# Second attention: the weights of the heads applied to the value products, not to the probabilities

## The chip, the cores and the metric

One core of one Trainium2 chip runs the whole program. The metric is the device time of one execution in microseconds; the kernel before takes 2165.64 us, the median of three runs (2165.51 to 2166.29).

## The reference, cut to what matters

The program is four blocks on `x` (32 sequences of 128 tokens with 128 channels), each a conditioning part followed by a feed-forward part. The change lies in the conditioning part of the last block, an attention with 16 heads of 8 channels:

```python
Q, K, V = (proj(Wq, bq), proj(Wk, bk), proj(Wv, bv))        # 32 x 16 heads x 128 x 8
lam = LAMBDA_MAX * jnp.exp(-ALPHA * u_prev.reshape(Bb))
use_sparse = lam >= SPARSE_THRESHOLD
scores = jnp.einsum('bhqd,bhkd->bhqk', Q, K) * scale
bias = lam[:, None, None, None] * prior_bias[None, None]
dense_out = jnp.einsum('bhqk,bhkd->bhqd', jax.nn.softmax(scores + bias, axis=-1), V)
...
out = jnp.where(use_sparse[:, None, None, None], sparse_out, dense_out)
return out.transpose(0, 2, 1, 3).reshape(Bb, Ss, Dd) @ Wo.T + bo
```

The sparse branch is a softmax over 32 listed keys of each token. The kernel puts both branches into one softmax by a plane of biases on the scores, and multiplies each sequence's probabilities by a factor of that sequence. Behind the attention stands a mixture of eight experts (`_L3_ffn_ref`), whose router takes two experts for each token.

## The kernel before

`attention` is called twice, for the first block (`first`) and for the last; the second call is meant here. It runs eight rounds `r` of four sequences (512 tokens). A round has 16 tiles `n`: tile n is one sequence (n // 4) with four heads, 128 tokens by 4 x 128 scores. The five engines each have a program of their own, written out by hand in the order of issue; semaphores, named by what they count, order them among each other. Within a round the programs go through eight steps `p`, of two tiles each, and are skewed against each other so that several tiles are under way.

A tile's way: TensorE puts the bias plane and the scores into a bank (`scores` L1310, `products` L1316); VectorE takes the negative maxima (`maxima` L1600); ScalarE writes the exponentials to `probs` with their sums (`exponentials` L1487); VectorE takes the reciprocals of the sums and multiplies them by the sequence's factor (`reciprocals` L1607, L1610); GpSimd multiplies the tile's probabilities by them (`normalise` L1758); TensorE turns the tile (`turn` L1330); VectorE evacuates it (`evacuate` L1615); TensorE multiplies it by the values into bank 6 (`weighted` L1344). In step p TensorE turns tiles 2p and 2p + 1, makes the scores of tiles 2p + 6 and 2p + 7 (from step 5 on those of the next round), and makes the value products of the two tiles before. The last pair's products (`gather`) come in step 0 of the next round.

One bank, `misc`, serves everything else on TensorE, at one matmul group a step, each waiting until the one before has been read: `project` (L1279, queries in step 0 and keys in step 1 of the round to come, from the tokens that VectorE's `load`, L1588, copies into `xg`), `third` (L1292, its values), `project_out` (L1360, step 3), and the router's work on the round before: `route` (L1244), `turn_tokens` (L1251), and in step 0 `rank` (L1146 to L1149), which counts the choices of the tokens so far. VectorE's share of the router is `gate_compare` (L1068 to L1082, step 6), `gate_keep` (L1088 to L1096, step 7, ends with the signal `chosen` that `rank` waits for), `gate_position` (L1122), `gate_place` and `gate_weigh`. `turn_answers` (L1260) and VectorE's `add_answers` (L1571) bring the results of the expert layer before into the tokens, two rounds ahead. ScalarE's `heads` (L1480) takes bank 6 to `att`, with the bias of the values. GpSimd also places the values (L1734), makes the bias planes of the next round (L1742, L1746) and issues the indirect DMAs of both expert layers (L1710, L1719).

In TensorE's step 0 `rank` stands between the turns and the scores:

```python
turn(r, 2 * p)
turn(r, 2 * p + 1)
if not first and p == 0 and r >= 2:
    rank(r - 2)
if 2 * p + 6 < NS:
    score_pair(r, odd, 2 * p + 6)
```

Of the kernel before, what the change touches and what calls it, by code (L numbers as in the profile page):

```python
# [8 lines left out]
ALU = mybir.AluOpType  # L9
# [6 lines left out]
GB = 4  # L16
# [1135 lines left out]
def attention(nc, m, d, sig, layer):  # L1152
# [13 lines left out]
    den = sb([P, 8, HQ])  # L1166
    recip = sb([P, 2, 8, HQ])
    att = sb([P, N])
    proj = m.wproj if first else weight(m, "Wo3")
# [10 lines left out]
    else:  # L1180
# [6 lines left out]
        scattered, s_at = m.cats_in, 16 * B + 16 * 2 * B  # L1187
    extra = (dict(pe_at=1, zeroed=1, posg=1, posb=1, pe_prow=1, prow=1, rq=1, pe_sreg=1, regmax=1, regexp=1, pe_preg=1, pregt=1, pe_regv=1, regv=1)
             if first else dict(xg=1, lamg=1, pe_v=1, vnat=1, dense=2))
# [3 lines left out]
    sem, at = sig.phase(whole=whole, pe_q=1, qn=1, pe_k=1, kn=1, km=1, pen=1, pe_s=NS, negmax=NS, exps=NS, recips=NS // 2, normed=NS, pe_t=NS,  # L1193
                  probst=NS, used=NS // 2, vm=GB, att=1, pe_y=1, y=1, dve_step=NS // 2 + (2 if first else 0), **extra)
# [5 lines left out]
    with nc.Block() as block:  # L1200
# [31 lines left out]
        def _(pe):  # L1232
            def rank(r):
                if r == 0:
                    pe.wait_ge(sem["zeroed"], at("zeroed", 0))
                    pe.wait_ge(sem["causal"], at("causal", 0))
                pe.wait_ge(sem["chosen"], at("chosen", 0, r + 1))
                pe.wait_ge(sem["xo"], at("xo", 0, min(r + 2, R - LEAD)))
                rank_choices(pe, sem, f, misc[:, 0:GB * E3], r)

            def route(r):
# [21 lines left out]
            def project(r, which):  # L1263

                if first:
                    x = m.y0t[:, tokens(r)]
                    w = m.wqkv[:, which, :]
                else:
                    x = xg[:, :]
                    w = weight(m, ("Wq3", "Wk3")[which])  # L1270
                if which == 0 and not first:
                    pe.wait_ge(sem["xg"], at("xg", r))
                    if 2 <= r:
                        pe.wait_ge(sem["xo"], at("xo", 0, min(r - 1, R - LEAD)))
# [50 lines left out]
            def turn(r, n):  # L1325

                pe.wait_ge(sem["normed"], at("normed", r, n + 1))
                pe.wait_ge(sem["probst"], at("probst", r, n - 1))
                for i in range(HQ):
                    last = pe.transpose(ps[4 + n % 2][:, i * S:(i + 1) * S], probs[:, n % 4, i, :], m.ident[:, :])  # L1330
                last.then_inc(sem["pe_t"], 1)

            def weighted(r, q):

                j = q // 2
                if q == 0:
                    pe.wait_ge(sem["att"], at("att", r, 0))
# [97 lines left out]
            if not first:  # L1435
                pe.wait_ge(sem["tok"], at("tok", 0))
            project_out(R - 1)

        @block.scalar
        def _(act):  # L1440
# [32 lines left out]
            def heads(r):  # L1473
# [3 lines left out]
                else:  # L1477
                    act.wait_ge(sem["used"], at("used", r))
                    act.wait_ge(sem["pe_y"], at("pe_y", r, 0))
                    act.activation(att[:, :], ps[6][:, :], ACT.Identity, bias=bias(m, "bv")).then_inc(sem["att"], 1)  # L1480

# [9 lines left out]
            def one(r, odd, is_first, is_last):  # L1491
                for p in range(NS // 2):
                    for n in (2 * p + 4, 2 * p + 5):
# [40 lines left out]
            for n in range(4):  # L1534
                exponentials(0, n)
            rounds(act, one)
            heads(R - 1)

        @block.vector
        def _(v):  # L1540
# [62 lines left out]
            def reciprocals(r, odd, q, step):  # L1603
# [5 lines left out]
                share = m.half[:, 0:1] if first else lamg[:, odd, 2, q // 2:q // 2 + 1]  # L1609
                v.tensor_scalar(recip[:, 1, two, :], recip[:, 0, two, :], share, None, ALU.mult).then_inc(sem["recips"], 1)  # L1610
# [14 lines left out]
            def one(r, odd, is_first, is_last):  # L1625
                step = Steps(at, "dve_step", r)
                step.n = AHEAD
                for p in range(NS // 2):
# [8 lines left out]
                    if first and p == 7:  # L1637
# [3 lines left out]
                        for j in range(GB):  # L1641
                            last = v.scalar_tensor_tensor(regv[:, j, :, :], m.bank(7, C)[0:H * REG, j, :].rearrange(
                                "p (h d) -> p h d", h=H), rstat[:, 2, j:j + 1], m.regmask[:, :, :], ALU.mult, ALU.mult)
                        last.then_inc(sem["regv"], 1)
                    evacuate(r, 2 * p)
                    if not first and p == 0 and r >= 2:
                        if r == 2:
                            v.wait_ge(sem["ramps"], at("ramps", 0))
                        gate_position(v, sem, at, f, choices, r - 1)
                    evacuate(r, 2 * p + 1)  # L1650
# [9 lines left out]
                    elif not is_last:  # L1660
                        reciprocals(r + 1, 1 - odd, p + 2 - NS // 2, step)
                    if p == 0 and not is_last:
                        load(r + 1, 1 - odd)
                    if not first:
# [8 lines left out]
                        if p == 6 and r:  # L1673
                            gate_compare(v, sem, at, far, m, r)
                        if p == 7 and r + LEAD < R:
                            add_answers(r)
                        if p == 7 and r:
# [17 lines left out]
            assert step.n == AHEAD  # L1695
            rounds(v, one)
            finish(R - 1)
            if not first:
                far.end()

        @block.gpsimd
        def _(pool):
# [58 lines left out]
            def one(r, odd, is_first, is_last):  # L1761
                for p in range(NS // 2):
                    for n in (2 * p + 4, 2 * p + 5):
                        if n % 2:
                            if p in (0, 2):
                                values_free(r, 2 + p // 2)
                            if p in (4, 6) and not is_last:
                                values_free(r + 1, p // 2 - 2)
                        if n < NS:
                            normalise(r, n)  # L1770
                        elif not is_last:
                            normalise(r + 1, n - NS)
                        if not first and p < 4 and r + LEAD < R:
# [21 lines left out]
            for j in range(2):  # L1795
                values_free(0, j)
                place_values(0, j)
            for n in range(4):
                normalise(0, n)
            rounds(pool, one)  # L1800
# [1549 lines left out]
```

## Time and profile before

| | |
|---|---|
| median of the timed runs | 2165.64 us |
| the profiled execution, its own time | 2151.44 us |
| its span, first to last instruction | 2149.4 us |
| TensorE busy (share of the span) | 1824.3 us (85%) |
| VectorE busy | 1215.5 us (57%) |
| ScalarE busy | 1130.5 us (53%) |
| GpSimd busy | 826.4 us (38%) |

The rows below come from one profiled execution. PE is TensorE, PEld its loading of weights, DVE VectorE, ACT ScalarE, POOL GpSimd. Times are in microseconds from the span's start. PEclk is the granted TensorE clock as a share of its full 2.4 GHz. An f32 matmul is recorded as two instructions. The second attention runs from about 1470 to 1898 us.

### The profile page before, as it was taken

How to read it: one execution, taken by the hardware profiler on the slowest of the kernel's cores; microseconds unless marked ns; L12 is line 12 of the kernel's file. 1: busy time of each engine (PE TensorE's matmuls, PEld its weight loads, DVE VectorE, ACT ScalarE, POOL GpSimd, SP SyncE). 2: the span in 40 equal slices, each digit the busy share in tenths (PEclk: the TensorE clock that was granted, in tenths of full speed). 3: DMA queues.
4: the chain of work that ended last, by engine and by line, in shares of the span. 5: the costliest groups of instructions: out<-in, count | busy, mean ns of one | idle time of the engine just before them, and what ended most of it. 6: DMA issues, size and time to landing. Idle time of an engine off the chain costs nothing. (4 is left out here: it accounts for less than half of the span.)

```text
span 2149.4 us, 32604 instructions
## 1 busy us (share of the span) xinstructions
PE 1824.3 (85%) x9344; PEld 1102.0 (51%) x9344; DVE 1215.5 (57%) x3079; ACT 1130.5 (53%) x3471; POOL 826.4 (38%) x884
## 2 busy tenths in 40 slices
PE   1999859999959999999998889966998888938974
PEld 1566625656634444444445449962544444527953
DVE  5455648888845645556544443323567777754522
ACT  2344338888826676676674435534555555514520
POOL 4211115545560000000000665543657775556656
PEclk9999959999979999999998889987989998968975
DMA  5000043000054444434442112222000000002333
GB/s 131 16 11 10 1 180 135 2 0 1 1 174 135 122 130 127 130 127 133 124 144 67 46 43 71 71 55 68 13 11 20 21 20 15 11 30 74 94 66 77
DMA packets 109413, 145.20 MB, mean 68 GB/s; under 512 B 20050, under 2 KB 62114, under 8 KB 109282
## 3 DMA queue, kind: packets, MB, share of 16 engines
q1 hardware_dynamic: 92978, 114.26, 17.3%
q0 software_dynamic: 14208, 29.13, 5.5%
q8 instruction: 57, 0.93, 0.2%
q14 instruction: 74, 0.61, 0.1%
q10 hardware_dynamic: 2096, 0.27, 0.1%
HBM read 105.05 MB, written 38.54 MB: 67 GB/s over the span
## 5 line engine op out<-in xcount | busy, mean ns | idle before, releaser
L1487 ACT ACTIVATE arena<-bank,arena 128x128 f32<-128x128 f32 x1024 | 363.3, 384 | 172.1 <-DVE arena L1600 82.7
L1758 POOL TENSOR_TENSOR arena<-arena 128x512 f32<-128x512 f32 x256 | 267.8, 1060 | 292.2 <-DVE arena L1610 290.0
L1960 PE MATMUL bank<-arena 128*128 128x512 f32 x544 | 283.1, 603 | 19.3 <-DVE arena L2136 18.5
L1945 PE MATMUL bank<-arena 128*128 128x512 f32 x544 | 280.2, 597 | 0.0
L2136 DVE TENSOR_TENSOR arena<-arena 128x512 f32<-128x512 f32 x256 | 174.0, 691 | 186.1 <-ACT arena L2016 171.5
L1600 DVE TENSOR_REDUCE arena<-bank 128x4 f32<-128x512 f32 x256 | 164.3, 683 | 122.7 <-PE bank L1316 122.5
L2010 ACT ACTIVATE arena<-bank 128x512 f32<-128x512 f32 x272 | 162.1, 596 | 135.6 <-PE bank L1945 134.8
L1487 ACT ACTIVATION_READ_ACCUMULATOR arena<-bank,arena 128x1 f32 x1024 | 228.2, 223 | 0.0
L2700 POOL MEMSET arena<- 128x128 bf16 x1 | 0.2, 205 | 524.7 <-POOLq L3292 524.7
L2016 ACT ACTIVATE arena<-arena 128x512 f32<-128x512 f32 x272 | 171.3, 630 | 25.8 <-ACT arena L2010 1.4
L1310 PE MATMUL bank<-arena 128*128 128x512 f32 (+1 forms) x384 | 176.6, 571 | 9.0 <-POOL arena L1746 4.9
L1960 PEld LDWEIGHTS bank<-arena 128*128 128x128 f32 x544 | 99.5, 190 | 163.8 <-issue 102.1
L1615 DVE COPY arena<-bank 128x512 f32<-128x512 f32 x256 | 165.0, 682 | 30.1 <-PE bank L1330 29.5
L1945 PEld LDWEIGHTS bank<-arena 128*128 128x128 f32 x544 | 100.8, 192 | 115.1 <-issue 108.8
L1344 PEld LDWEIGHTS bank<-arena 128*32 128x32 f32 x2048 | 103.7, 111 | 95.5 <-issue 65.5
L1316 PE MATMUL bank<-arena 32*128 32x512 f32 x512 | 150.3, 664 | 0.0
L1330 PE MATMUL bank<-arena 128*128 128x128 f32 x1024 | 140.3, 280 | 10.7 <-POOL arena L1758 8.6
L1330 PEld LDWEIGHTS bank<-arena 128*128 128x128 f32 x1024 | 118.4, 144 | 44.3 <-issue 30.6
L1344 PE MATMUL bank<-arena 128*32 128x128 f32 x2048 | 138.7, 280 | 0.4 <-DVE arena L1615 0.4
L986 POOL TENSOR_TENSOR arena<-arena 128x512 f32<-128x512 f32 x32 | 41.9, 1338 | 173.7 <-DVE arena L862 173.7
L2728 POOL DMA_INDIRECT arena<-sorted,arena x78 | 79.1, 1014 | 61.4 <-PE bank L2389 46.5
L3120 POOL DMA_INDIRECT arena<-sorted,arena x78 | 74.8, 959 | 38.4 <-PE bank L2829 22.6
(535 smaller groups left out, 3213.6 us busy)
## 6 DMA issues: line engine op xcount, KB each, us to landing
arena<-rows SPq DMA_DIRECT2D x512, 128.0 KB
sorted<-arena SPq DMA_DIRECT2D x32, 512.0 KB
answers<-arena SPq DMA_DIRECT2D x78, 128.0 KB, 1.8
arena<-sorted,arena POOLq DMA_INDIRECT x156, 2.6
arena<-x SPq DMA_DIRECT2D x8, 256.0 KB
arena<-L_ffn_W SPq DMA_DIRECT2D x1, 2048.0 KB, 12.2
sorted<-arena POOLq DMA_INDIRECT x128
arena<-answers,arena POOLq DMA_INDIRECT x128, 2.5
```

The costliest lines, as they stand in the source:

```text
L1310: pe.matmul(bank, unit[:, :], bc(pen[:, odd, n // 4, :].unsqueeze(1), [P, HQ, S]), start=True, stop=False)
L1330: last = pe.transpose(ps[4 + n % 2][:, i * S:(i + 1) * S], probs[:, n % 4, i, :], m.ident[:, :])
L1344: last = pe.matmul(ps[6][32 * g:32 * g + 32, j * S:(j + 1) * S], m.vm[:, n, 32 * i:32 * i + 32], pt[:, n % 4, i, :], start=(j == 0 and i = ...
L1487: last = act.activation(probs[:, n % 4, i, :], ps[n % 4][:, i * S:(i + 1) * S], ACT.Exp, bias=negmax[:, n % 8, i:i + 1], accum_out=den[:, ...
L1600: v.tensor_reduce(negmax[:, n % 8, :], ps[n % 4][:, :].rearrange("q (i k) -> q i k", k=S), AX.X, ALU.max, negate=True).then_inc(sem["negma ...
L1615: v.tensor_copy(pt[:, n % 4, :, :], m.bank(4 + n % 2, S)).then_inc(sem["probst"], 1)
L1758: pool.tensor_tensor(probs[:, n % 4, :, :], probs[:, n % 4, :, :], bc(recip[:, 1, n % 8, :].unsqueeze(2), [P, HQ, S]), ALU.mult).then_inc( ...
L1945: pe.matmul(ps[n % 2][:, :], m.up1[:, n, :], c1[:, :], start=True, stop=True).then_inc(sem["pe_up"], 1)
L1960: pe.matmul(ps[4][:, :], m.down1[:, n, :], g[:, slot(n), :], start=(n == 0), stop=(n == NT - 1)).then_inc(sem["pe_down"], 1)
L2010: act.activation(h[:, n % 2, :], ps[n % 2][:, :], ACT.Relu).then_inc(sem["h"], 1)
L2016: act.activation(sq[:, n % 3, :] if n < T1 else g[:, slot(n), :], h[:, n % 2, :], ACT.Square).then_inc(sem["hw"], 1)
L2136: v.tensor_tensor(g[:, slot(n), :], sq[:, n % 3, :], wb[:, n % 4, :], ALU.mult).then_inc(sem["g"], 1)
```

## The change

In the second attention the probabilities stay as the exponentials are, and TensorE turns them without a wait for GpSimd. The factor of each token and head is applied to the result, 512 x 128, after the value products. For that VectorE writes the factors into `shares`, repeated over the eight channels of a head; in step 7 four f32 matmuls with the identity (`spread_shares`) bring them to channels by tokens in `misc`; ScalarE copies them to `spread` (`copy_shares`, step 0 of the next round); VectorE multiplies bank 6 by them (`scale_heads`, step 0), and `heads` reads that product in step 1. `rank` moves behind the scores and the gather of step 0, `gate_position` behind `scale_heads`, and `add_answers` to the front of step 7.

```diff
@@ TensorE
+            def spread_shares(r, odd):
+                pe.wait_ge(sem["recips"], at("recips", r))
+                if r:
+                    pe.wait_ge(sem["tok"], at("tok", 0, r))
+                pe.wait_ge(sem["xo"], at("xo", 0, min(r + 1, R - LEAD)))
+                for j in range(GB):
+                    by_head = shares[:, odd, 4 * j:4 * j + 4, :, :].rearrange("p g i d -> p (g i d)")
+                    last = pe.matmul(misc[:, j * S:(j + 1) * S], by_head, m.ident[:, :], start=True, stop=True)
+                last.then_inc(sem["pe_read"], 1)
...
-                pe.wait_ge(sem["normed"], at("normed", r, n + 1))
+                pe.wait_ge(sem["normed" if first else "exps"], at("normed" if first else "exps", r, n + 1))
...
-                    if not first and p == 0 and r >= 2:
-                        rank(r - 2)
                     if 2 * p + 6 < NS:
                         score_pair(r, odd, 2 * p + 6)
...
                     elif not is_first:
                         gather(r - 1)
+                    if not first and p == 0 and r >= 2:
+                        rank(r - 2)
...
+                    if not first and p == 7:
+                        spread_shares(r, odd)
@@ ScalarE
+            def copy_shares(r):
+                act.wait_ge(sem["pe_read"], at("pe_read", r))
+                act.wait_ge(sem["gated"], at("gated", r, 0))
+                act.activation(spread[:, :], misc[:, :], ACT.Copy).then_inc(sem["spread"], 1)
...
-                    if p == 0 and not is_first:
+                        if not first and (p, n % 2) == (0, 0) and not is_first:
+                            copy_shares(r - 1)
+                    if p == (0 if first else 1) and not is_first:
                         heads(r - 1)
@@ VectorE
+                v.tensor_scalar(shares[:, odd, 2 * q:2 * q + 2, :, :], bc(recip[:, 0, two, :].unsqueeze(3), [P, 2, HQ, DH]), share, None,
+                                ALU.mult).then_inc(sem["recips"], 1)
...
+            def scale_heads(r):
+                v.wait_ge(sem["used"], at("used", r))
+                v.wait_ge(sem["spread"], at("spread", r))
+                v.wait_ge(sem["att"], at("att", r, 0))
+                v.tensor_tensor(raw_att[:, :], ps[6][:, :], spread[:, :], ALU.mult).then_inc(sem["gated"], 1)
...
+                    if not first and p == 7 and r + LEAD < R:
+                        add_answers(r)
                     evacuate(r, 2 * p)
-                    if not first and p == 0 and r >= 2:
-                        if r == 2:
-                            v.wait_ge(sem["ramps"], at("ramps", 0))
-                        gate_position(v, sem, at, f, choices, r - 1)
                     evacuate(r, 2 * p + 1)
...
+                    if not first and p == 0 and not is_first:
+                        scale_heads(r - 1)
+                        if r == 2:
+                            v.wait_ge(sem["ramps"], at("ramps", 0))
+                        if r >= 2:
+                            gate_position(v, sem, at, f, choices, r - 1)
                     if p == 0 and not is_last:
                         load(r + 1, 1 - odd)
@@ GpSimd
-                        if n < NS:
-                            normalise(r, n)
-                        elif not is_last:
-                            normalise(r + 1, n - NS)
+                        if first:
+                            if n < NS:
+                                normalise(r, n)
+                            elif not is_last:
+                                normalise(r + 1, n - NS)
+                        elif n % 2 == 0:
+                            pool.wait_ge(sem["exps"], at("exps", r, 2 * p + 1))
```

## Rows read from the trace of the kernel before

**Rows 1.** Windows of rounds 0, 1, 2 to 6, 7: length, busy (instructions), PEclk, DMA.
```profile
1482.78:1534.94 52.16, 44.67 (x256) 23.58 (x256) 28.75 (x59) 27.89 (x139) 31.34 (x33) 0.93 0.04 11
1534.94:1581.41 46.47, 44.15 (x288) 24.70 (x286) 31.66 (x64) 28.61 (x138) 29.59 (x31) 1.00 0.05 13
1581.41:1853.78 272.37, 240.19 (x1453) 130.66 (x1452) 197.46 (x416) 143.14 (x690) 179.59 (x184) 0.92 0.06 18
1853.78:1897.70 43.92, 38.00 (x269) 22.10 (x269) 31.73 (x76) 19.34 (x100) 24.75 (x28) 0.92 0.05 16
```
The busy columns are PE, PEld, DVE, ACT, POOL in this order.

**Rows 2.** TensorE's waits, 1482.78 to 1897.70: who for whom, total, times, longest.
```profile
PE bank L1146 <- DVE arena L1096: 25.1, 6, 4.7
PE bank L1330 <- POOL arena L1758: 5.5, 4, 2.9
PE bank L1310 <- POOL arena L1746: 4.9, 6, 2.0
```

**Rows 3.** TensorE in order of time, step 0 of round 4: start, length, [idle before].
```profile
1690.23 1.22 PE L1330 MATMUL bank<-arena 128*128 128x128 f32 x8
...
1696.16 0.21 PE L1146 MATMUL bank<-arena 128*128 128x32 bf16 x1 [4.70 <-DVE arena L1096]
...
1696.31 3.76 PE L1310 MATMUL bank<-arena 128*128 128x512 f32 x4
...
1703.69 1.10 PE L1279 MATMUL bank<-arena 128*128 128x512 f32 x2 [1.25 <-issue]
```

**Rows 4.** TensorE in order of time, from step 2 into step 3 of round 1.
```profile
1552.47 1.16 PE L1292 MATMUL bank<-arena 128*128 128x128 f32 x8
1553.47 1.04 PE L1330 MATMUL bank<-arena 128*128 128x128 f32 x8
1554.34 1.88 PE L1310 MATMUL bank<-arena 128*128 128x512 f32 x4
...
1557.21 1.07 PE L1344 MATMUL bank<-arena 128*32 128x128 f32 x16
```

**Rows 5.** Groups by line, GpSimd, 1482.78 to 1897.70: busy us, mean ns.
```profile
L1758 POOL TENSOR_TENSOR arena<-arena 128x512 f32<-128x512 f32 x128 | 136.0, 1069 | 143.1 <-DVE arena L1610 140.8
```

**Rows 6.** VectorE, with one GpSimd product, in order of time, round 4.
```profile
1685.50 0.18 DVE L1068 TENSOR_REDUCE arena<-arena 128x4 f32<-128x32 f32 x1
...
1689.40 1.28 DVE L1615 COPY arena<-bank 128x512 f32<-128x512 f32 x2
...
1692.16 0.68 DVE L1571 TENSOR_TENSOR arena<-bank,arena 128x512 f32<-128x512 f32 x1
...
1692.76 0.89 DVE L1088 TENSOR_TENSOR arena<-arena 128x256 f32<-128x256 f32 x1
...
1694.14 1.54 DVE L1092 TENSOR_SCALAR arena<-arena 128x32 f32<-128x32 f32 x1
1694.58 1.05 POOL L1758 TENSOR_TENSOR arena<-arena 128x512 f32<-128x512 f32 x1
...
1695.92 0.18 DVE L1096 CAST arena<-arena 128x32 bf16<-128x32 f32 x1
...
1703.06 0.42 DVE L1588 TENSOR_SCALAR arena<-arena 128x512 f32<-128x512 f32 x1
```

**Rows 7.** VectorE in order of time, the same lines behind the attention.
```profile
1911.99 0.19 DVE L1068 TENSOR_REDUCE arena<-arena 128x4 f32<-128x32 f32 x1
...
1914.02 0.42 DVE L1088 TENSOR_TENSOR arena<-arena 128x256 f32<-128x256 f32 x1
...
1915.36 0.28 DVE L1096 CAST arena<-arena 128x32 bf16<-128x32 f32 x1
```

**Rows 8.** TensorE in order of time, two stalls of round 0.
```profile
1493.42 1.10 PE L1279 MATMUL bank<-arena 128*128 128x512 f32 x2 [2.17 <-DVE arena L1588]
...
1519.33 3.31 PE L1310 MATMUL bank<-arena 128*128 128x512 f32 x4 [1.98 <-POOL arena L1746]
```

**Rows 9.** TensorE, `rank` of round 7.
```profile
1857.55 0.19 PE L1146 MATMUL bank<-arena 128*128 128x32 bf16 x1 [2.54 <-DVE arena L1096]
```

More of the change, by code:

```diff
@@ L1167, in attention @@
     recip = sb([P, 2, 8, HQ])
+    if not first:
+        shares = sb([P, 2, NS, HQ, DH])
+        spread = sb([P, N])
+        raw_att = sb([P, N])
     att = sb([P, N])
@@ L1187, in attention @@
         scattered, s_at = m.cats_in, 16 * B + 16 * 2 * B
-    extra = (dict(pe_at=1, zeroed=1, posg=1, posb=1, pe_prow=1, prow=1, rq=1, pe_sreg=1, regmax=1, regexp=1, pe_preg=1, pregt=1, pe_regv=1, regv=1)
-             if first else dict(xg=1, lamg=1, pe_v=1, vnat=1, dense=2))
+    extra = (dict(normed=NS, pe_at=1, zeroed=1, posg=1, posb=1, pe_prow=1, prow=1, rq=1, pe_sreg=1, regmax=1, regexp=1, pe_preg=1, pregt=1, pe_regv=1, regv=1)
+             if first else dict(pe_read=1, spread=1, gated=1, xg=1, lamg=1, pe_v=1, vnat=1, dense=2))
     whole = None if first else dict(zeroed=3, causal=2, ramps=1, pe_log=R - 1, logit=R - 1, prob=R - 1, turned=R - 1, tok=R - 1,
@@ L1192, in attention @@
                                     turned2=R - LEAD, xo=R - LEAD, route_step=149)
-    sem, at = sig.phase(whole=whole, pe_q=1, qn=1, pe_k=1, kn=1, km=1, pen=1, pe_s=NS, negmax=NS, exps=NS, recips=NS // 2, normed=NS, pe_t=NS,
+    sem, at = sig.phase(whole=whole, pe_q=1, qn=1, pe_k=1, kn=1, km=1, pen=1, pe_s=NS, negmax=NS, exps=NS, recips=NS // 2, pe_t=NS,
                   probst=NS, used=NS // 2, vm=GB, att=1, pe_y=1, y=1, dve_step=NS // 2 + (2 if first else 0), **extra)
@@ L1237, in rank @@
                 pe.wait_ge(sem["chosen"], at("chosen", 0, r + 1))
-                pe.wait_ge(sem["xo"], at("xo", 0, min(r + 2, R - LEAD)))
+                pe.wait_ge(sem["spread"], at("spread", r + 1))
                 rank_choices(pe, sem, f, misc[:, 0:GB * E3], r)
+            def spread_shares(r, odd):
[7 more added lines that the diff above has]
+                last.then_inc(sem["pe_read"], 1)
             def route(r):
@@ L1272, in project @@
                     pe.wait_ge(sem["xg"], at("xg", r))
-                    if 2 <= r:
-                        pe.wait_ge(sem["xo"], at("xo", 0, min(r - 1, R - LEAD)))
+                    if r:
+                        pe.wait_ge(sem["spread"], at("spread", r - 1, 0))
                     if 3 <= r:
@@ L1336, in weighted @@
                 if q == 0:
-                    pe.wait_ge(sem["att"], at("att", r, 0))
+                    pe.wait_ge(sem["att" if first else "gated"], at("att" if first else "gated", r, 0))
                 if q % 2 == 0:
@@ L1436, in _ @@
                 pe.wait_ge(sem["tok"], at("tok", 0))
+                pe.wait_ge(sem["spread"], at("spread", R - 1))
             project_out(R - 1)
@@ L1477, in heads @@
                 else:
-                    act.wait_ge(sem["used"], at("used", r))
+                    act.wait_ge(sem["gated"], at("gated", r))
                     act.wait_ge(sem["pe_y"], at("pe_y", r, 0))
-                    act.activation(att[:, :], ps[6][:, :], ACT.Identity, bias=bias(m, "bv")).then_inc(sem["att"], 1)
+                    act.activation(att[:, :], raw_att[:, :], ACT.Identity, bias=bias(m, "bv")).then_inc(sem["att"], 1)
+            def copy_shares(r):
+                act.wait_ge(sem["pe_read"], at("pe_read", r))
+                act.wait_ge(sem["gated"], at("gated", r, 0))
+                act.activation(spread[:, :], misc[:, :], ACT.Copy).then_inc(sem["spread"], 1)
             def exponentials(r, n):
@@ L1536, in _ @@
             rounds(act, one)
+            if not first:
+                copy_shares(R - 1)
             heads(R - 1)
@@ L1609, in reciprocals @@
                 share = m.half[:, 0:1] if first else lamg[:, odd, 2, q // 2:q // 2 + 1]
-                v.tensor_scalar(recip[:, 1, two, :], recip[:, 0, two, :], share, None, ALU.mult).then_inc(sem["recips"], 1)
+                if first:
+                    v.tensor_scalar(recip[:, 1, two, :], recip[:, 0, two, :], share, None, ALU.mult).then_inc(sem["recips"], 1)
+                    return
+                if q == 0:
+                    v.wait_ge(sem["pe_read"], at("pe_read", r - 1, 0))
+                v.tensor_scalar(shares[:, odd, 2 * q:2 * q + 2, :, :], bc(recip[:, 0, two, :].unsqueeze(3), [P, 2, HQ, DH]), share, None,
+                                ALU.mult).then_inc(sem["recips"], 1)
             def evacuate(r, n):
@@ L1674, in one @@
                             gate_compare(v, sem, at, far, m, r)
-                        if p == 7 and r + LEAD < R:
-                            add_answers(r)
                         if p == 7 and r:
@@ L1696, in _ @@
             rounds(v, one)
+            if not first:
+                scale_heads(R - 1)
+                far.end()
             finish(R - 1)
-            if not first:
-                far.end()
         @block.gpsimd
@@ L1768, in one @@
                                 values_free(r + 1, p // 2 - 2)
-                        if n < NS:
-                            normalise(r, n)
-                        elif not is_last:
-                            normalise(r + 1, n - NS)
+                        if first:
+                            if n < NS:
[4 more added lines that the diff above has]
+                            pool.wait_ge(sem["exps"], at("exps", r, 2 * p + 1))
                         if not first and p < 4 and r + LEAD < R:
@@ L1797, in _ @@
                 place_values(0, j)
-            for n in range(4):
-                normalise(0, n)
+            if first:
+                for n in range(4):
+                    normalise(0, n)
             rounds(pool, one)
```

## The prediction

> **What bounds the kernel now.** I read the busy shares by slices first, to place the second attention, then a table of its rounds, then TensorE's waits, then the instructions of one round in order of time. The edit touches only the stretch from 1482.78 to 1897.70 us, 414.9 us of eight rounds [rows 1]. TensorE works in 367 us of it. Round 1 shows what a round costs when nothing stalls: 44.15 us of TensorE work at a granted clock of 1.00, in 46.47 us. Rounds 2 to 6 take 272.37 us, 54.5 each, at a clock of 0.92. So 8 us a round are lost there, in two forms. 272.37 - 240.19 = 32.2 us are idle, and of the 240.19 us of work 240.19 - 5 x 44.15 = 19.4 us are the same work at a lower clock, 3.9 a round.
>
> The list of waits [rows 2] tells who takes the idle time. The largest is `rank` (L1146), 25.1 us in six waits of up to 4.7 us for VectorE's L1096, the last cast of `gate_keep`. The products on GpSimd (L1758) cost TensorE only 5.5 us directly, and L1746 (the bias planes, queued behind the products on GpSimd) 4.9 us. Round 4 [rows 3] shows the shape: the turns of step 0 begin at 1690.23, `rank` goes at 1696.16 after 4.70 us of idling, the next four score matmuls take 3.76 us (1.88 in a clean step [rows 4]), and `project` (L1279) idles 1.25 us more. So the bound is TensorE's stream, and the place to win is step 0 of each round; the 128 products, 136.0 us of GpSimd [rows 5], are mostly beside the path.
>
> **What the change removes.** First, the wait of `rank`. It is now issued after the scores and the gather. A clean step [rows 4] is 1.00 (extra matmul) + 3.74 (turns, scores) + about 1.0 (value products). In round 4 `gate_compare` begins at 1685.50, 4.73 us ahead of the turns of step 0; with `spread_shares` between (1.0, below) the turns come 5.73 us behind it, and `rank` another 3.74 + 1.0 = 4.74 later: 10.5 us after `gate_compare` begins.
>
> Does VectorE get to L1096 in that time? Today [rows 6] it takes 3.90 us for `gate_compare` (1685.50 to the evacuation at 1689.40) and 3.34 for `gate_keep` (1692.76 to 1696.10). Part of that is GpSimd: L1092, 128 x 32, takes 1.54 us and ends within 0.05 us of the product that runs beside it (1694.58 + 1.05). The same lines behind the attention, with no product running, take 2.03 us (1911.99 to 1914.02) and 1.6 (1914.02 to 1915.64) [rows 7]. What GpSimd still issues there, the indirect DMAs, may hold some of it: between 0 and 1.9 + 1.7 = 3.6 us remain; I take 0, as the lines that were long stand beside products. The sum from `gate_compare`: 2.0, the moved `add_answers` 0.68 (L1571), evacuations 1.3, maxima 1.2, reciprocals 0.4, `gate_keep` 1.6: `chosen` at 7.2 us, 3.3 before TensorE asks. With all 3.6 us kept, it is 10.8, a wait of 0.3. So the 4.7 us go either way, and with them the clock loss behind them.
>
> Second, `turn` no longer waits for products: 5.5 us, with 2.9 of it ahead of round 0. Third, the bias planes come in time, 4.9 us, since GpSimd's queue is shorter by half: the products are 136.0 of 265 us [rows 1, 5].
>
> **What it adds on TensorE.** `spread_shares`: four f32 matmuls of 128 x 128, the form of L1292, 1.00 us from its start to the next line's [rows 4]. Once a round, uncovered: 8 us in all, of which the last round's hides under VectorE's tail.
>
> **What it adds ahead of `project`.** This is the chain that I expect to be late next. `project` of the next round waits for `xg`, which VectorE's `load` (L1588) writes at the end of step 0, now behind `scale_heads` and `gate_position`. In round 4 `load` runs at 1703.06, right behind the step's reciprocals, and TensorE has idled 1.25 us when L1279 begins at 1703.69 [rows 3, 6]. Into that chain come `scale_heads`, one 128 x 512 product out of a bank, priced by L1571 at 0.68, and `gate_position`, 0.18 as L1096, also on 128 x 32; `rank` fills 0.15 of the gap on TensorE. 1.25 + 0.68 + 0.18 - 0.15 = 2.0 us a round. This needs the maxima to be on time, right behind the scores of step 0 (5.73 + 3.74 = 9.5 us after `gate_compare` begins): VectorE is free of `gate_keep` and two evacuations at 7.2 + 1.3 = 8.5, or at 12.1 with the 3.6 us kept. So the stall is 2.0 at best and 2.0 + 2.6 = 4.6 at worst; I take 2.0. `copy_shares`, `heads` and the wider `shares` product are costed at nothing: ScalarE works 28.6 of 46 us a round and VectorE 31.7 to 39 [rows 1], so they lie in idle time; if VectorE's cover were gone, each 0.1 us would be in the stall above. Behind the waiting `project` in TensorE's queue stand the turns of step 1, and nothing else of the round goes on without them.
>
> **The clock after such a stall.** Two stalls of about that length stand in round 0 [rows 8]: after 2.17 us of idling L1279 took 1.10 us for two, as in round 4, so at the full 2.4 GHz; after 1.98, some tenths behind a shorter wait, four score matmuls took 3.31 instead of 1.88, so part of them ran at 1.2. The price is thus 0 to 3.9 a stall (the mean of rounds 2 to 6); I take 2.2, the loss of round 4 (3.76 for 1.88 and some tenths behind it), in four stalls of ten. The Trainium skill's page "TensorE: Matmul & The Clock Gate", section "HAM oscillation — how this bites in real kernels", says that idle gaps between bursts of matmuls throw the engine back to its half clock, burst after burst. Taken of every stall here, that would be the first rival below; the two rows disagree with each other on it.
>
> **The sum,** in the profiled execution's own time:
> - Round 0 [rows 1]: 52.16 - 44.67 = 7.5 us are idle now, of which the 2.2 ahead of L1279 [rows 8] stay, while the first exponentials and maxima run; a mean clock of 0.93 is 14% of the time at half speed, 7.3 us, of which half is lost, 3.7. 5.3 + 3.7 less the 1.0 of `spread_shares`: gain 8.0.
> - Round 1: 44.15 + 1.0 + 1.95 = 47.1 against 46.47. Loss 0.6.
> - Rounds 2 to 6: each 44.15 + 0.15 + 1.0 + 2.0 = 47.3; round 6 turns no answers, 0.5 less. 236.0 against 272.37. Gain 36.4.
> - Round 7: no `project` follows, so no stall: the wait of `rank`, 2.5 [rows 9], and the slow score matmuls behind it, 1.9 as in round 4, go; in the tail the waits for products (some 2.2 of the 5.5) give way to `scale_heads`, 0.7, and to about 1.0 that VectorE still has of `gate_keep` ahead of it. Gain 4.9.
>
> Together 48.7; less 0.4 x 6 x 2.2 = 5.3 for the clock, 43.4. The execution took 2151.44 us (span 2149.4); the median of the timed runs is 2165.64, 0.66% above. 2151.4 - 43.4 = 2108.0, and by the same ratio 2122 us.
>
> **The rivals.**
> - *Every stall at `project` drops the clock.* For it: the 1.98 us stall did. Against it: the 2.17 one did not. 2.2 to 3.9 us in six rounds: gain 25 to 35, 2130 to 2140 us. Chance 0.20.
> - *VectorE stays held by GpSimd*, through the indirect DMAs that remain (16 in most rounds). The stall is then 4.6, 13 us more over five rounds, and each costs clock: gain 12 to 23, 2142 to 2153 us. For it: L1092 began 0.44 us before the product that it ended with [rows 6], so something else was in its way first. Against it: its end follows the product. Chance 0.12.
> - *Slower: the wait goes over to `project`, and grows.* All that it now waits for hangs on one bank (`misc`): `spread_shares` must wait for `add_answers`, the ScalarE copy for that, `scale_heads` for the copy, `load` for both. It decides from a stall of 10 us a round (2.0 + 48.7 / 6). A copy that waited a whole step more (some 5.7 us twice over, at `spread_shares` and at `scale_heads`) would give 11.4 + 2.0, 3.3 beyond that point, and in six rounds 20 us more than now: 2186. Against it: the sum has `add_answers` done 3 us after `gate_compare` begins, and TensorE asks for it at 4.7. Chance 0.06.
> - *No change,* because the ends meet by chance: 0.03. *A larger gain,* should the stall be hidden: 0.04.
>
> My forecast, gain 40 to 49 (2116 to 2125 us), has 0.55. The range reaches into the second rival: 2113 to 2146. Faster by over 0.2% (4.3 us, about what a measurement here can tell) 0.91, within it 0.03, slower 0.06.
>
> **What would show it.** Right: no wait at L1146's line above 1 us; `project` idling about 2 us in rounds 1 to 6, ended by `load`; rounds of 47 to 48 us; `gate_compare` near 2.0 and `gate_keep` near 1.6 us; no wait for the bias planes; a granted clock near 1.00. Wrong: a wait at the new matmuls, at `project` of 4 us or more, or slow matmuls behind it; VectorE's gate lines as long as now.

## The result, and the profile after

The changed kernel takes 2106.46 us (median of four runs, 2101.98 to 2110.18) against 2165.65 for the kernel before beside it: ratio 0.9749, 95% interval 0.9719 to 0.9779. Both kernels were timed again in a second set: 2100.9 against 2158.35 (14 runs, 2154.17 to 2166.77), ratio 0.9738 (0.9694 to 0.9782). The forecast was 2122 with a range of 2113 to 2146: the direction and most of the mechanism within the rounds were right, the gain was larger than forecast.

The windows of the changed kernel, cut at the same instructions as [rows 1] (length, then PE, PEld, DVE, ACT, POOL busy with their instructions, granted clock, DMA share, GB/s):

```profile
1495.96:1541.56 45.60, 43.29 (x266) 24.21 (x265) 28.10 (x62) 28.05 (x140) 13.67 (x17) 0.96 0.05 14
1541.56:1588.25 46.69, 44.78 (x297) 25.61 (x296) 29.23 (x67) 28.97 (x139) 12.23 (x16) 1.00 0.05 12
1588.25:1826.39 238.14, 229.46 (x1494) 131.63 (x1493) 164.27 (x420) 144.83 (x695) 90.79 (x104) 0.98 0.07 20
1826.39:1865.65 39.26, 36.73 (x279) 21.86 (x277) 27.35 (x73) 20.41 (x102) 7.96 (x9) 0.98 0.05 15
```

Together 369.7 us where [rows 1] have 414.9: 45.2 us less, 43.4 were forecast. Rounds 2 to 6 take 238.14 (forecast 236.0 and some clock), against 272.37. TensorE's waits of this stretch, the answer to [rows 2]:

```profile
PE bank L1294 <- DVE arena L1122: 8.7, 5, 1.7
PE bank L1294 <- DVE arena L1615: 4.2, 2, 2.3
PE bank L1375 <- ACT arena L1498: 1.9, 1, 1.9
...
```

No wait is left at `rank` (L1146), at the turns or for the bias planes. What is left is the one wait that the prediction named as late next: `project` (now L1294) for `gate_position` and `load` (L1122, L1615). The 1.9 us at L1375 are the last `project_out`, which waits for `heads` (L1498) behind `scale_heads`. Step 0 of round 4 on TensorE, against [rows 3]:

```profile
1682.41 1.16 PE L1253 MATMUL bank<-arena 128*128 128x128 f32 x8
1683.41 1.04 PE L1345 MATMUL bank<-arena 128*128 128x128 f32 x8
1684.28 1.88 PE L1325 MATMUL bank<-arena 128*128 128x512 f32 x4
...
1688.15 0.19 PE L1146 MATMUL bank<-arena 128*128 128x32 bf16 x1
...
1690.18 2.04 PE L1294 MATMUL bank<-arena 128*128 128x512 f32 x2 [1.74 <-DVE arena L1122]
```

`spread_shares` (L1253) takes 1.00 us to the next line's start. The stall is 1.74 us. Behind it L1294 takes 2.04 us where [rows 3] have 1.10: here the clock fell to 1.2 GHz. VectorE in the same round, against [rows 6]:

```profile
1677.88 0.18 DVE L1068 TENSOR_REDUCE arena<-arena 128x4 f32<-128x32 f32 x1
...
1683.18 0.42 DVE L1088 TENSOR_TENSOR arena<-arena 128x256 f32<-128x256 f32 x1
...
1684.09 0.18 DVE L1092 TENSOR_SCALAR arena<-arena 128x32 f32<-128x32 f32 x1
...
1684.51 0.18 DVE L1096 CAST arena<-arena 128x32 bf16<-128x32 f32 x1
...
1688.85 0.68 DVE L1655 TENSOR_TENSOR arena<-bank,arena 128x512 f32<-128x512 f32 x1
1689.45 0.18 DVE L1122 TENSOR_TENSOR arena<-bank,arena 128x32 f32<-128x32 f32 x1
1689.55 0.42 DVE L1615 TENSOR_SCALAR arena<-arena 128x512 f32<-128x512 f32 x1
```

L1092 takes 0.18 us instead of 1.54, L1088 0.42 instead of 0.89. `chosen` comes 6.8 us after `gate_compare` begins (1677.88 to 1684.69), and `rank` is issued 10.3 us after it.

**Behind round 7.** The sum of the prediction ended with the last window. Behind it stands `all_engine_barrier`, which the two profiles book to the queues PEq and POOLq (L3320 before, L3367 after). GpSimd's last scatter of the attention, the barrier, and the first matmuls of the next stage, in the kernel before:

```profile
1897.40 0.97 POOL L1719 DMA_INDIRECT sorted<-arena  x1 [0.30 <-issue]
...
1906.87 0.18 POOL L3096 IOTA arena<- 128x39 f32 x1 [8.50 <-POOLq L3320]
1906.88 1.84 PE L2809 MATMUL bank<-arena 128*128 128x8 f32 x8 [9.20 <-PEq L3320]
```

and in the changed kernel:

```profile
1856.02 0.95 POOL L1762 DMA_INDIRECT sorted<-arena  x1 [0.30 <-issue]
...
1865.69 0.75 DVE L1663 TENSOR_SCALAR arena<-bank,arena 128x512 f32<-128x512 f32 x1 [2.83 <-PE bank L1375]
...
1867.07 0.18 POOL L3143 IOTA arena<- 128x39 f32 x1 [10.10 <-POOLq L3367]
1867.09 1.85 PE L2856 MATMUL bank<-arena 128*128 128x8 f32 x8 [1.44 <-PEq L3367]
```

Before, everybody waits for GpSimd: it issues its last scatter as TensorE ends, and goes on 8.50 us later; TensorE idles 9.20 us. After, GpSimd is done 8.7 us ahead of TensorE's end (1856.97 against 1865.65), and TensorE idles 1.44, 0.75 of it while VectorE finishes the last tokens (L1663). That is 7.8 us more of gain.

**The accounts of the two profiled executions**, whose spans are 2149.4 and 2108.2: rounds -45.2; the gap at the barrier -7.8; from the next stage's first matmul to the end 242.5 against 241.1, -1.4; the lead-in from the first `project` to the first window 18.90 against 21.76, +2.9; and the first `project` itself starts at 1463.88 against 1474.20, +10.3, though the code ahead of it is the same. Together -41.2.

### The profile page after: what moved, and what is told of

Same layout as the page of the kernel before. It is cut to its first block and busy times, and to the rows that moved or that the text cites. A ratio compares the mean times of both kernels' runs of the same rounds, so it can differ in the third digit from the quotient of the medians.

```text
span 2108.2 us, 32674 instructions
## 1 busy us (share of the span) xinstructions
PE 1823.4 (86%) x9408; PEld 1110.6 (53%) x9408; DVE 1175.2 (56%) x3087; ACT 1133.0 (54%) x3479; POOL 686.1 (33%) x756
## 5 line engine op out<-in xcount | busy, mean ns | idle before, releaser
L1801 POOL TENSOR_TENSOR arena<-arena 128x512 f32<-128x512 f32 x128 | 131.8, 1051 | 149.2 <-DVE arena L1638 149.2
L1325 PE MATMUL bank<-arena 128*128 128x512 f32 (+1 forms) x384 | 164.7, 538 | 4.2 <-DVE arena L1621 3.4
L986 POOL TENSOR_TENSOR arena<-arena 128x512 f32<-128x512 f32 x32 | 40.9, 1308 | 180.6 <-DVE arena L862 180.6
```

The source lines that it names most:

```text
L1325: pe.matmul(bank, unit[:, :], bc(pen[:, odd, n // 4, :].unsqueeze(1), [P, HQ, S]), start=True, stop=False)
```

## Experiments

All ran beside the kernel before, in three sets (its medians: 2158.35, 2159.68, 2159.29, of 14 to 16 runs). "The phase" is the time from the first `project` of the second attention to the next stage's first matmul; it leaves the differing starts out.

| kernel | median us | ratio (95%) | phase | gap at the barrier |
|---|---|---|---|---|
| before, profiled above | 2165.65 | | 443.0 | 9.20 |
| before_again | 2161.6 | 0.9999 (0.9982 to 1.0016) | 445.2 | 9.75 |
| after, profiled above | 2106.46 | 0.9749 (0.9719 to 0.9779) | 392.9 | 1.44 |
| after_again | 2100.9 | 0.9738 (0.9694 to 0.9782) | 392.9 | 1.47 |
| order_only | 2144.75 | 0.9923 (0.9892 to 0.9953) | 423.8 | 9.74 |
| no_products | 2099.65 | 0.9711 (0.9677 to 0.9744) | 387.2 | 1.51 |
| idle_products | 2143.95 | 0.9933 (0.9912 to 0.9954) | 423.3 | 7.73 |
| early_scatter | 2161.81 | 0.9999 (0.9982 to 1.0016) | 446.1 | 1.77 |
| defer_scatter | 2159.91 | 1.0000 (0.9985 to 1.0015) | 437.3 | 2.16 |
| late_scatter | 2109.89 | 0.9764 (0.9741 to 0.9787) | 399.6 | 8.55 |
| no_spread | 2107.2 | 0.9758 (0.9737 to 0.9780) | 387.7 | 1.44 |
| rank_early | 2123.96 | 0.9832 (0.9817 to 0.9847) | 406.1 | 1.44 |
| load_first | 2089.56 | 0.9673 (0.9654 to 0.9692) | 371.9 | 1.44 |

**Both kernels again.**

> The kernel before once more, to see where the 14 us lie between its profiled execution (2151.44 us) and its timed runs (2165.6). Theory: the stages ahead of the second attention vary from execution to execution with TensorE's clock, so the first project of the second attention moves (1463.9 us in the profile of before, 1474.2 in that of after) while the phase itself, from there to the first router matmul of the stage behind it, stays within 1 us of 443.0. Rival: the phase itself takes longer in a slow execution, so a part of the measured gain of 59 us is a phase that was slower than the profile showed; then it is 450 us or more in an execution of 2165 us.

> The changed kernel once more, beside the others of this call. Theory: its phase takes 392.9 us within 3 us, and what its executions differ by (2102 to 2110 us) lies ahead of the phase and in how many of the six stalls at project drop the clock (three of six in the profile, 1.7 us each). Rival: it lies behind the phase, in the last expert stage.

The phases repeat within 2.2 us and 0.1 us, and so do the gaps. Behind the phase the two profiles of the changed kernel take 241.1 and 241.0 us, so what they differ by lies ahead of it. The first `project` starts at 1475.02 and 1465.19: this time the kernel before has the late start. Early starts compared give 2151.44 against 2100.96 us (50.5), late ones 2164.09 against 2110.18 (53.9).

**The order alone, and the products alone.** The first moves `rank` and `gate_position` in the kernel before; the second takes GpSimd's products out of it, so that the probabilities stay undivided, and leaves the order.

> The kernel before with the order of step 0 alone changed: rank behind the scores and the gather, gate_position ahead of load; the products stay on GpSimd. Theory (both halves of the change count, and VectorE is held by the products): chosen still comes 10.6 us after gate_compare begins, so rank waits about 1 us in place of 4.7, and project 3 to 4 us in place of 1.25; 3 to 5 us a round saved in six rounds, 2140 to 2150 us, and the gap behind the phase stays at 9 us. Rival (the order is the whole change): rank's wait gone without a new one, 2115 us or less.

```diff
-                    if not first and p == 0 and r >= 2:
-                        rank(r - 2)
...
                         gather(r - 1)
+                    if not first and p == 0 and r >= 2:
+                        rank(r - 2)
...
-                    if not first and p == 0 and r >= 2:
-                        if r == 2:
-                            v.wait_ge(sem["ramps"], at("ramps", 0))
-                        gate_position(v, sem, at, f, choices, r - 1)
                     evacuate(r, 2 * p + 1)
...
+                    if not first and p == 0 and r >= 2:
+                        if r == 2:
+                            v.wait_ge(sem["ramps"], at("ramps", 0))
+                        gate_position(v, sem, at, f, choices, r - 1)
                     if p == 0 and not is_last:
                         load(r + 1, 1 - odd)
```

> The kernel before with the 128 products left out of the second attention (its probabilities are not divided by their sums, nothing stands in their place) and the order of step 0 as before. Theory: gate_compare takes 2.0 us in place of 3.9 and gate_keep 1.6 in place of 3.3, so rank's wait shrinks from 4.7 to some 1.6 us without any new order, the waits for products (5.5) and for the bias planes (4.9) go, and the gap behind the phase shrinks from 9.2 to 1.5 us, since GpSimd issues its last scatters earlier: 2105 to 2115 us. Rival (products are beside the path, the order is what counts): rank still waits over 3 us, 2140 us or more.

```diff
-                        if n < NS:
-                            normalise(r, n)
-                        elif not is_last:
-                            normalise(r + 1, n - NS)
+                        if first:
...
+                        elif n % 2 == 0:
+                            pool.wait_ge(sem["exps"], at("exps", r, 2 * p + 1))
```

TensorE's waits of order_only, rounds and barrier:

```profile
PE bank L1279 <- DVE arena L1122: 15.7, 5, 3.2
PE bank L2809 <- PEq L3320: 9.7, 1, 9.7
PE bank L1146 <- DVE arena L1096: 9.6, 5, 5.9
PE bank L1330 <- POOL arena L1758: 5.5, 4, 2.9
PE bank L1310 <- POOL arena L1746: 4.9, 6, 2.0
...
```

and of no_products:

```profile
PE bank L1146 <- DVE arena L1096: 10.1, 6, 1.9
PE bank L1279 <- issue: 6.2, 5, 1.2
PE bank L1279 <- DVE arena L1588: 3.5, 2, 2.2
PE bank L2813 <- PEq L3324: 1.5, 1, 1.5
...
```

The last of the waits at L1146 in order_only, 5.9, belongs to the next stage. With the order alone `rank` still waits 0.93 us in four rounds, `project` waits 3.2, and the barrier's gap stays: 14 us of gain. Without the products the wait of `rank` falls from 4.7 to 1.75 us in the old order, the waits for products and bias planes go, and so does most of the gap: 59 us of gain (2099.65 us where 2105 to 2115 were expected), as much as the whole change brings, which has the spread to pay for. So GpSimd's products were the load on the path, through VectorE and through the barrier, though TensorE waited directly for them only 5.5 us in all.

**The products put back, for nobody.** Changed kernel, with the same 128 products on GpSimd into a tile that no one reads.

> The changed kernel with 128 products of the old size put back on GpSimd, at the old place behind the reciprocals, into a tile that nobody reads or waits for. Theory (GpSimd holds VectorE): gate_compare and gate_keep go back to some 3.9 and 3.3 us, project waits 3.5 to 4.5 us in place of 1.7, more of the stalls drop the clock, and the gap behind the phase is 8 to 9 us again because the last scatters go out late: 20 to 35 us slower than the changed kernel, 2122 to 2140 us. Rival (the products cost only through those who waited for them): the rounds stay at 46.7 to 48.4 us and at most the gap returns, 2112 us or less.

```diff
+            def product(r, n):
+                pool.wait_ge(sem["recips"], at("recips", r, n // 2 + 1))
...
+                pool.tensor_tensor(idle[:, :].rearrange("p (i k) -> p i k", k=S), bc(m.np[:, :].unsqueeze(1), [P, HQ, S]),
+                                   bc(m.quad[:, :].unsqueeze(2), [P, HQ, S]), ALU.mult).then_inc(sem["normed"], 1)
```

```profile
PE bank L1295 <- DVE arena L1122: 14.3, 5, 2.9
PE bank L2868 <- PEq L3379: 7.7, 1, 7.7
PE bank L1326 <- POOL arena L1790: 5.8, 6, 2.7
...
```

Nothing waits for them, and they take back 37 to 43 us: the barrier's gap returns, the bias planes are late again, the stall at `project` grows from 1.74 to 2.9 us. VectorE shows why:

```profile
1697.05 0.42 DVE L1079 TENSOR_TENSOR arena<-arena 128x256 f32<-128x256 f32 x1
1697.51 1.76 DVE L1082 TENSOR_TENSOR arena<-arena 128x256 f32<-128x256 f32 x1
...
1707.88 0.85 DVE L1616 TENSOR_SCALAR arena<-arena 128x512 f32<-128x512 f32 x1
```

and beside it GpSimd, with one of the products:

```profile
1696.67 1.23 POOL L1763 DMA_INDIRECT sorted<-arena  x1 [0.16 <-POOL arena L1808]
1697.92 1.05 POOL L1808 TENSOR_TENSOR arena<-arena 128x512 f32<-128x512 f32 x1
```

L1079 and L1082 have the same shape. The first, beside an indirect DMA, takes 0.42 us; the second, which begins 0.41 us ahead of the product and ends 0.30 behind it, takes 1.76. `load` takes 0.85 us where the changed kernel has 0.42. `gate_compare` is back at 3.9 us as expected, `gate_keep` only at 1.8 where 3.3 were expected. The Trainium skill's page "SBUF — State Buffer", section "Who interferes with whom", says that VectorE instructions with two inputs in SBUF contend with a GpSimd instruction that reads it; the rows of L1082 agree.

**The barrier.** Three kernels move GpSimd's last scatters: in the changed kernel the last two wait for `scale_heads` (late_scatter); in the kernel before the last round's eight go out in step 4 (early_scatter) or behind the barrier (defer_scatter).

> The changed kernel with the last two scatters of the last round held back until scale_heads of that round. Theory (the phase ends some 8.5 us after GpSimd's last scatter, whatever the other engines do): the first router matmul of the next stage comes 8 to 9 us after the last scatter, 6 to 7 us later than in the changed kernel: 2111 to 2113 us beside 2105. Rival (the gap of 9.2 us before was something else, the loading of the next stage's code): no change, 2105 us.

> The kernel before with the eight scatters of the last round issued together in step 4 of that round, nothing else. Theory: the gap between the last projection and the next stage's first router matmul shrinks from 9.2 us to about 1.5, the rounds stay as they are: 7 us faster than before, or a little less where the scatters hold up the products. Rival: the gap stays at 9 us and the time with it.

> Kernel before; the eight indirect scatters that GpSimd issues in the last round of the second attention are issued in the next stage, behind its first iotas, instead. Theory (the next stage starts 8.5 us after GpSimd's last instruction, whichever that is): GpSimd now ends with its last product, some 6 us earlier (last product 1892.1, last scatter 1898.4 in the profile of before), TensorE's gap ahead of the next stage's first matmuls falls from 9.2 to about 3 us, and the phase from the first project to those matmuls from 443-445 to about 438 us. The eight scatters, 10 us, fit ahead of the next stage's own scatters, which start 17.7 us into it. In all about 6 us faster than before, ratio 0.997. Rival (the gap belongs to the transfers themselves, or is the fixed price of a stage): the gap stays at 8 to 9 us or the phase stays at 443 to 446, ratio 1.000.

```diff
@@ late_scatter
+                            if is_last and p == 7:
+                                pool.wait_ge(sem["gated"], at("gated", r))
                             scatter_tokens(r - 2, p - 4, n % 2)
@@ early_scatter
-                        if not first and p >= 4 and r >= 2:
+                        if not first and p >= 4 and r >= 2 and not is_last:
                             scatter_tokens(r - 2, p - 4, n % 2)
+                        if not first and p == 4 and is_last and n % 2 == 0:
+                            for j in range(GB):
+                                for k in range(2):
+                                    scatter_tokens(r - 2, j, k)
@@ defer_scatter, the attention and the next stage
-                        if not first and p >= 4 and r >= 2:
+                        if not first and p >= 4 and r >= 2 and not is_last:
                             scatter_tokens(r - 2, p - 4, n % 2)
...
-            for r in (LATE, LATE + 1):
+            for r in (LATE - 1, LATE, LATE + 1):
```

GpSimd around the barrier in late_scatter:

```profile
1858.11 0.96 POOL L1762 DMA_INDIRECT sorted<-arena  x1 [0.30 <-issue]
1867.57 0.18 POOL L3145 IOTA arena<- 128x39 f32 x1 [8.50 <-POOLq L3369]
```

in early_scatter:

```profile
1908.91 0.97 POOL L1719 DMA_INDIRECT sorted<-arena  x1 [0.30 <-issue]
1909.90 3.03 POOL L1758 TENSOR_TENSOR arena<-arena 128x512 f32<-128x512 f32 x3
1921.44 0.18 POOL L3100 IOTA arena<- 128x39 f32 x1 [8.51 <-POOLq L3324]
```

and in defer_scatter:

```profile
1897.54 2.04 POOL L1758 TENSOR_TENSOR arena<-arena 128x512 f32<-128x512 f32 x2 [2.24 <-DVE arena L1610]
1907.44 0.18 POOL L3096 IOTA arena<- 128x39 f32 x1 [7.86 <-POOLq L3321]
```

late_scatter brings the gap back to 8.55 and the phase to 399.6: two scatters cost 6.7 us. early_scatter was expected to save 7 and saved nothing: the gap fell to 1.77, but eight scatters in a row stood ahead of products for which the turns then waited 8.8 us, and GpSimd's last instruction was now a product, 8.51 us ahead of the barrier's end. So the 8.5 us hang on GpSimd's last instruction, a scatter or a product, and not on scatters alone; what fills them is not shown. defer_scatter agrees, though with 7.86 us in place of 8.5: phase 437.3 (438 expected) and gap 2.16. The time did not fall, however: from the next stage's first matmul to the end it takes 250.6 us instead of the 242.5 and 241.8 of the two profiles of the kernel before. The eight scatters now stand ahead of that stage's own, and TensorE there waits 29.0 us for the gathers that follow the scatters (L2829), where those two profiles have 21.0 and 20.9. The 6 us of the expectation went there.

**The spread, the place of rank, and the last stall.**

> Changed kernel with the four f32 matmuls that spread the shares replaced by one matmul of 32 columns, so the attention's scaling uses wrong shares: the work of spreading is left out. Theory (the spread stands uncovered on TensorE's stream): each round is some 0.9 us shorter, 45.8 us in a round without a clock drop, the phase 7 us shorter than 392.8, about 2095 where the changed kernel takes 2102 to 2106; ratio to before 0.970. The stall ahead of project stays at 1.7 us, since it hangs on VectorE and the scores. Rival (the spread is hidden under the stall ahead of project): rounds stay at 46.7 and the stall grows to 2.6 us, no change of time.

```diff
-                        spread_shares(r, odd)
+                        pe.matmul(misc[:, 0:E3], m.ident[:, :], m.ident[:, 0:E3], start=True, stop=True)
```

In place of the four matmuls stands one of 32 columns, so the factors are wrong and nearly all of the spreading is left out. The phase is 5.2 us shorter, 7 were expected. The stall stays at 1.74, but now all five of the stalls of rounds 2 to 6 drop the clock, so that each of these rounds takes 47.7. The median, 2107.2, shows no gain.

> Changed kernel with rank put back between the turns and the scores of step 0, where the kernel before has it. Theory (the 4.7 us wait went because VectorE's gate lines are no longer held by GpSimd's products): VectorE's last cast ends 0.4 us after TensorE would ask, so the wait is 0.4 to 0.6 us in six rounds, the time 0 to 4 us above the changed kernel. Rival (the wait went because rank was moved): the wait is 2 us or more, with slow score matmuls behind it, 15 to 25 us above the changed kernel.

```diff
                     turn(r, 2 * p + 1)
+                    if not first and p == 0 and r >= 2:
+                        rank(r - 2)
...
                         gather(r - 1)
-                    if not first and p == 0 and r >= 2:
-                        rank(r - 2)
```

```profile
...
PE bank L1146 <- ACT arena L1503: 10.7, 6, 1.8
PE bank L1294 <- DVE arena L1122: 9.8, 5, 2.0
...
```

Round 4 in order of time:

```profile
1687.58 0.18 DVE L1096 CAST arena<-arena 128x32 bf16<-128x32 f32 x1
...
1689.30 0.18 PE L1146 MATMUL bank<-arena 128*128 128x32 bf16 x1 [1.79 <-ACT arena L1503]
```

Both expectations missed the cause. 0.4 to 0.6 us were expected, for VectorE; the wait is 1.8, and the one it waits for is ScalarE's `copy_shares` (L1503). The factors and `rank` share the bank `misc`, and the factors must be read out first. The time rises by 18 to 23 us, the phase by 13. VectorE's `chosen` comes at 1687.76, 0.25 us after TensorE begins to wait (1689.30 - 1.79 = 1687.51). So in the changed kernel `rank`'s new place saves little of a wait for VectorE; it is needed because the spread uses the same bank.

> The changed kernel with VectorE's load moved to the front of step 0, behind the evacuations, and gate_position right behind the maxima, so that project waits for neither the reciprocals nor scale_heads. Theory (project's stall is VectorE's chain behind the maxima): it falls from 1.73 us to some 0.6 in rounds 2 to 6 and to nearly nothing in round 1, and the clock no longer drops behind it (three times 1.7 us in the profile): 9 to 13 us faster than the changed kernel, 2092 to 2097 us. Rival (what project really waits for is ScalarE's copy or the gather): less than 3 us faster.

```diff
                     evacuate(r, 2 * p + 1)
+                    if not first and p == 0 and not is_last:
+                        load(r + 1, 1 - odd)
...
+                    if not first and p == 0 and r >= 2:
+                        if r == 2:
+                            v.wait_ge(sem["ramps"], at("ramps", 0))
+                        gate_position(v, sem, at, f, choices, r - 1)
                     if p + 2 < NS // 2:
                         reciprocals(r, odd, p + 2, step)
```

```profile
1665.68 0.42 DVE L1615 TENSOR_SCALAR arena<-arena 128x512 f32<-128x512 f32 x1
...
1667.00 1.29 DVE L1627 TENSOR_REDUCE arena<-bank 128x4 f32<-128x512 f32 x2 [0.83 <-PE bank L1331]
1668.23 0.19 DVE L1122 TENSOR_TENSOR arena<-bank,arena 128x32 f32<-128x32 f32 x1
```

`load` (L1615) depends on nothing that stands ahead of it in step 0. Put at the front, with `gate_position` (L1122) right behind the maxima, it leaves a stall of 0.4 us at `project`, now for `gate_position`; no stall drops the clock, and rounds 2 to 5 take 45.4 us each, what TensorE's own work comes to (44.15 + 0.15 + 1.0). 2089.56 us (2092 to 2097 expected) is the best of all kernels here.

## Why the prediction missed

**Right.** The bound and the chain that is late next. `rank` waits for nothing; `chosen` at 6.8 us (7.2 forecast), asked at 10.3 (10.5). `gate_compare` 1.9 and `gate_keep` 1.5 (2.0 and 1.6): VectorE was held by the products, and with the indirect DMAs that remain its gate lines are as short as behind the attention ([rows 7]). The spread 1.00 a round. The stall at `project` 1.74, ended by L1122 and L1615 (2.0). Rounds 2 to 6 47.6 each on average (47.3 and some clock). Rounds in all 45.2 of gain (43.4), of them 4.7 in round 7 (4.9).

**Mis-sized, in ways that cancel.** The clock: four stalls of ten at 2.2 us were taken. A drop need not show in the matmul right behind the stall: in round 4 of no_spread that pair took 1.10 us, and only the turns behind it were slow, 1.81 where they take 1.04. From `project` for the queries to `project` for the keys it is 5.67 us where the clock holds and 7.2 to 7.4 where it drops. Counted so, four of seven stalls of 1.7 to 2.3 us dropped the clock in the profile of the changed kernel (those of rounds 0, 3, 4 and 6), at 1.7 us each (a round of 48.4 against one of 46.7). Over four profiles (after, after_again, late_scatter, no_spread) 15 of 20 stalls of 1.74 us did; of the stalls of 2.6 to 3.2 us in order_only and idle_products all ten. The Trainium skill's rule on idle gaps ("TensorE: Matmul & The Clock Gate", "HAM oscillation — how this bites in real kernels"), taken of every stall as in the prediction's first rival, holds for these 15 of 20. So that rival's count was nearer than the forecast's four of ten; its price of 2.2 to 3.9 us was not.

**Failed: the sum stops at round 7.** It took the end of the last window, 1897.70, for the end of what the change touches. Round 7's term of 4.9 speaks of `rank`, products and `scale_heads`, and of no barrier. GpSimd's queue, however, was the last to reach the barrier, and the change empties that queue: 7.8 us by the rows, and late_scatter, defer_scatter and idle_products bear it out. The prediction put this term at nothing: it read the 136 us of products as "mostly beside the path" and did not follow GpSimd's queue past round 7. The rival of a larger gain (0.04) had another reason, a hidden stall; the stall of 1.74 us was not hidden.

**Failed: "by the same ratio 2122 us".** The step from the profiled execution's own time to the median added 14.2 us. The kernel before was profiled in an execution whose first `project` came at 1463.9, the earliest of thirteen profiles with the same code ahead of it (1463.9 to 1477.7), while its median of three, 2165.64, lies 6 to 7 us above the medians of 14 to 16 runs in the later sets. The phase is 50.1 and 52.3 us shorter in the two pairs of profiles; from 2159 that gives 2107 to 2109, against medians of 2106.46 and 2100.9. How far each median depends on which executions were timed stays open.

## What to carry to other kernels

An engine that is hardly ever waited for can still set the time, by holding another engine's instructions and by reaching a barrier last: put its work back where nobody needs it and see. Follow each queue that a change shortens to the next barrier, and end the sum there. In an in-order queue look for a step that stands behind others without needing them, as `load` did: moving it, with `gate_position`, took 21 us off the phase, where leaving out the spread took 5.

## What the hardware showed unexpectedly

Where GpSimd comes last, the barrier ends 8.5 us after its last instruction (before, order_only, idle_products, late_scatter, early_scatter), or 7.9 (defer_scatter). Where GpSimd was done early enough, in the changed kernel, it ends 1.4 us after TensorE's last instruction and 0.6 after VectorE's.

The same code takes up to 14 us more or less ahead of the attention. A part of it is TensorE's clock. One matmul pair of an early stage, in the kernel before:

```profile
65.93 1.10 PE L640 MATMUL bank<-arena 128*128 128x512 f32 x2 [0.15 <-DVE arena L870]
```

and in the changed kernel, 2.05 us for the same work:

```profile
65.57 2.05 PE L640 MATMUL bank<-arena 128*128 128x512 f32 x2
```

The next matmuls are slow as well, so that L654, of the same stage, first begins at 76.41 us in the one and at 82.33 in the other. That is 5.9 of the 10.3 us between the two starts of `project`; where the rest comes from is not shown.

And equal stalls, of 1.74 us each, behind the same work, dropped the clock in three rounds of five in the changed kernel, in four in late_scatter, and in five of five when the spread ahead of them was left out; whether the edit or chance made that difference stays open.
